# A new beginning for a two-stage attention and expert block: order of the first tiles, fillers, waits and loads

### What is the reference?

```python
# x, ctx: (4, 512, 256) float32; 16 heads of 16
def cross(query, key, value):                    # first half, biases, no mask
    q, k, v = query @ wq.T + bq, key @ wk.T + bk, value @ wv.T + bv
    attn = softmax(q_h @ k_h.T / 4)              # per head
    return concat_h(attn @ v_h)

def ffn(src):                                    # second half
    q, k, v = src @ Wq, src @ Wk_c @ Wk, src @ Wv_c @ Wv
    q, k = rope(q), rope(k)
    sa = concat_h(softmax(q_h @ k_h.T / 4) @ v_h) @ Wo
    x = rmsnorm(src + sa, norm1_w)
    shared = swiglu(x @ W_shared_in) @ W_shared_out
    h = swiglu(x @ W1_shared)
    # 2 groups of 4 experts, best group, top 2 of its experts with weights w
    routed = sum_e (h @ W2_experts[e]) * w[:, e]
    return rmsnorm(x + shared + routed, norm2_w)

x = x + tanh(g_xattn) * cross(layernorm(x), ctx, ctx)
x = x + tanh(g_ffn) * ffn(layernorm(x))
```

### What does the change do?

Only the beginning is touched.

- TensorE runs 24 products on zeros before its first real work, into a bank that is not in use.
- The value bias has a semaphore of its own. ScalarE waits for the four other bias loads only before the first key part, not before the first copy. It calls a Tanh on a constant ahead of all.
- The order for the second input is keys, first value tile, inputs turned, queries, second value tile. The value weight is turned before the second key tile.
- Three value tiles go to banks 2, 3 and 6 and not through the three rotating banks.
- The load of the first group's stack is waited for before the other groups' loads are issued.
- The second input's queries and last values are placed between the maxima at other places. The twelfth pair of maxima comes behind the first score product. VectorE and ScalarE have the second input's first value tile and query parts at other places.
- GpSimd fills the rows of ones behind the first statistics.

```diff
+FILL = 24
...
-    BEGIN = [2, 3, 6, 7, 0, 1, 4, 5, 8, 9]
+    BEGIN = [[2, 3, 6, 7, 0, 1, 4, 5, 8, 9], [2, 3, 6, 7, 8, 0, 1, 4, 5, 9]]
...
+    ASIDE = {("proj", 0, 8): 2, ("proj", 0, 9): 3, ("proj", 1, 9): 6}
...
+    SLOTS = [key for key in SLOTS if key not in ASIDE]
...
     def slot_bank(key):
-        return ps[:, SCORE_BANKS[SLOT[key] % 3], :]
+        return ps[:, ASIDE[key] if key in ASIDE else SCORE_BANKS[SLOT[key] % 3], :]
...
@@ sync
                     sp.dma_start(qs[0:STK, g], heads(scrq, NTERM, g)).then_inc(s_stk[g], 16)
+                    if n == 0 and g == 0:
+
+                        sp.wait_ge(s_stk[0], 64)
...
@@ gpsimd
-            pool.memset(stacks[96:P, 1, NG // 2:], 1.0).then_inc(s_one, 1)
-            pool.wait_ge(s_one, 1)
...
             stats(0)
+            for i in range(2):
+                pool.memset(stacks[96:P, 1, i * NG // 2:(i + 1) * NG // 2], 1.0).then_inc(s_one, 1)
+            pool.wait_ge(s_one, 2)
             stats(1)
-            pool.memset(stacks[96:P, 1, 0:NG // 2], 1.0).then_inc(s_one, 1)
-            pool.wait_ge(s_one, 2)
...
@@ scalar
-            act.dma_start(bv_bc[:], bv.unsqueeze(0).to_broadcast([P, D])).then_inc(s_wb, 16)
+            act.dma_start(bv_bc[:], bv.unsqueeze(0).to_broadcast([P, D])).then_inc(s_bv, 16)
+
+            act.wait_ge(s_pool, 1)
+            nc.scalar.activation(tg[:], mhalf[:, 0:2], ACT.Tanh)
...
                 normalise(0, 0)
                 normalise(0, 1)
+                act.wait_ge(s_wb, 16 * N_BIAS)
                 begin_parts(0, 1)
...
             def begin_second():
-                for t in BEGIN[:8]:
+                for t in BEGIN[1][:4] + BEGIN[1][5:9]:
...
-                    if t in (1, 5):
-                        first_part(1, int(t == 1))
+                    if t == 1:
+                        first_part(1, 1)
...
-            act.wait_ge(s_wb, 16 * N_BIAS)
             begin()
...
-            second_part(1, 0)
+            first_part(1, 0)
...
+                        if (gi, s) == (0, AT_COPY):
+                            second_part(1, 0)
...
@@ vector
+            V.memset(m2[:], 0.0).then_inc(s_ini, 1)
             V.memset(ps[:, 6, :], 0.0).then_inc(s_ini, 1)
...
-            V.memset(m2[:], 0.0).then_inc(s_ini, 1)
...
             weight(0, 2)
+            weight(2, 3)
             dve.wait_ge(s_wb, 16 * N_BIAS)
             begin_rest(0, 1)
             later_parts(1)
-            weight(2, 3)
             stats(1)
             begin_rest(0, 0)
             later_parts(0)
+            dve.wait_ge(s_bv, 16)
             cross_values(0, 0)
             cross_values(0, 1)
+            cross_values(1, 0)
             for q in range(LEAD):
                 row_max(q)
-                if q + 1 == PAIRS // NG:
-                    cross_values(1, 0)
+                if q == LEAD - 3:
                     cross_values(1, 1)
...
@@ tensor
             def take(key):
+                if key in ASIDE:
+                    return slot_bank(key)
...
             def begin():
-                for t in BEGIN:
+
+                pe.wait_ge(s_ini, 1)
+                for _ in range(FILL):
+                    MM(ps[:, 5, 0:2 * P], m2[:, 0, :], m2[:].rearrange("p i n -> p (i n)"), start=True, stop=True)
+                pe.wait_ge(s_id, 4)
+                for t in BEGIN[0]:
                     if t == 6:
                         turn_weight(1)
                         turn_weight(0)
-                    elif t == 0:
+                    elif t == 7:
                         turn_weight(2)
                     cross_tile(0, t)
-                for t in BEGIN[:6]:
+                for t in BEGIN[1][:5]:
                     cross_tile(1, t)
...
-            for q in range(LEAD):
+
+            second = [(cross_tile, 1, t) for t in range(CT)] + [(second_query, o, c) for o in range(2) for c in range(CT)]
+            second += [(second_value, 1, t) for t in range(2)]
+            between = {2: 2, 4: 1, 5: 1, 6: 1, 8: 1, 9: 1, 10: 1}
+            for q in range(LEAD - 1):
+                for f, a, b in second[:between.get(q, 0)]:
+                    f(a, b)
+                del second[:between.get(q, 0)]
                 if q == PAIRS // NG + 1:
                     turn_max(0)
+                if q == 0:
+
+                    emptied(("proj", 0, 9))
                 max_pair(q)
-
-                if q < 4:
-                    second_query(*divmod(q, 2))
-                elif q < 8:
-                    second_value(*divmod(q - 4, 2))
...
                         MM(take(("unit", u)), ks[:, g, h, kt * P:(kt + 1) * P], qs[:, g, h, :],
                            start=True, stop=True).then_inc(s_sT, 1)
+                        if u == 0:
+                            max_pair(LEAD - 1)
...
-N_BIAS, N_SMALL, N_LARGE, N_LATE = 5, 5, 10, 3
+N_BIAS, N_SMALL, N_LARGE, N_LATE = 4, 5, 10, 3
```

More of the change, by code:

```diff
@@ L111, in flamingo_block @@
                 hook(n, step, what, INST[n - 1][1], i)
-    BEGIN = [2, 3, 6, 7, 0, 1, 4, 5, 8, 9]
+    BEGIN = [[2, 3, 6, 7, 0, 1, 4, 5, 8, 9], [2, 3, 6, 7, 8, 0, 1, 4, 5, 9]]
     def kind_of(stage, m):
         return "fa" if stage == "fa" else "b" if m == 0 else INST[m][0]
+    ASIDE = {("proj", 0, 8): 2, ("proj", 0, 9): 3, ("proj", 1, 9): 6}
     SLOTS = []
     for m_ in range(2):
-        SLOTS.extend(("proj", m_, t_) for t_ in BEGIN)
+        SLOTS.extend(("proj", m_, t_) for t_ in BEGIN[m_])
     SLOTS.append(("turned", 0))
@@ L132, in flamingo_block @@
                 SLOTS.append(("proj" if what_ == "tile" else "fa", m_, i_))
+    STAGE = [key for key in SLOTS if key[0] in ("proj", "fa")]
+    SLOTS = [key for key in SLOTS if key not in ASIDE]
     SLOT = {key: k for k, key in enumerate(SLOTS)}
     FILLED, EMPTIED, done = {}, {}, {"A": 0, "V": 0}
-    EMPTYING = [key for key in SLOTS if key[0] == "proj" and key[1] < 2]
+    EMPTYING = [("proj", m_, t_) for m_ in range(2) for t_ in BEGIN[m_]]
     for a_ in range(NI * UNITS):
@@ L140, in flamingo_block @@
                         if what_ in ("empty", "faempty"))
-    for key in SLOTS:
-        if key[0] in ("proj", "fa"):
-            FILLED[key] = len(FILLED) + 1
+    for key in STAGE:
+        FILLED[key] = len(FILLED) + 1
     for key in EMPTYING:
@@ L349, in flamingo_block @@
         s_wb = sem("xattn_biases_loaded")
+        s_bv = sem("value_bias_loaded")
         s_hp = [sem(f"first_half_part{i}") for i in range(2)]
@@ L1443, in _ @@
             MM, TR = nc.tensor.matmul, nc.tensor.transpose
-            pe.wait_ge(s_id, 4)
             def turn_weight(j):
@@ L1623, in values @@
                 if kt == 0:
+                    if gi == 0:
+                        emptied(("proj", 1, 9))
                     ge(pe, s_oc, gi)
@@ L1633, in _ @@
             begin()
-            for q in range(LEAD):
+            second = [(cross_tile, 1, t) for t in range(CT)] + [(second_query, o, c) for o in range(2) for c in range(CT)]
[5 more added lines that the diff above has]
+                del second[:between.get(q, 0)]
                 if q == PAIRS // NG + 1:
                     turn_max(0)
+                if q == 0:
+                    emptied(("proj", 0, 9))
                 max_pair(q)
-                if q < 4:
-                    second_query(*divmod(q, 2))
-                elif q < 8:
-                    second_value(*divmod(q - 4, 2))
+            assert not second
             pe.wait_ge(s_one, 2)
```

### What does the profiler show before the change?

How to read it: one execution, slowest core, us unless ns; L and a number is a source line. 1 busy time by engine, 2 the same in 40 slices (tenths; PEclk the granted TensorE clock), 3 DMA queues, 4 the chain that set the end, 5 groups by cost and what they waited for, 6 DMA issues and landing times.

```text
span 791.8 us, 10350 instructions
## 1 busy us (share of the span) xinstructions
PE 746.5 (94%) x3510; PEld 342.7 (43%) x3510; DVE 512.4 (65%) x777; ACT 408.1 (52%) x766; POOL 225.6 (28%) x342
## 2 busy tenths in 40 slices
PE   5889999999999999999999999999999999989994
PEld 3432343243233233233323423425645755458883
DVE  2588847956978878878797798743366022623764
ACT  2437867777767767876675777683211122222000
POOL 3360222314315405304222410010105622400654
PEclk9989999999999999999999999999999999999997
DMA  7792334216215414513411341006003734000010
GB/s 233 207 256 57 81 84 144 79 32 204 63 50 164 122 41 126 141 41 94 146 43 40 125 112 47 1 2 213 0 0 125 272 115 133 0 1 1 34 41 34
DMA packets 51892, 73.31 MB, mean 93 GB/s; under 512 B 7808, under 2 KB 42880, under 8 KB 51840
## 3 DMA queue, kind: packets, MB, share of 16 engines
q1 hardware_dynamic: 47248, 63.80, 27.4%
q0 software_dynamic: 2816, 8.46, 2.8%
q10 hardware_dynamic: 1776, 0.40, 0.3%
HBM read 45.04 MB, written 27.33 MB: 91 GB/s over the span
## 4 chain that ended last, share of the span: by engine, by line
PE 75%; DVE 14%; ACT 5%; issue 3%; DMA 1%; POOL 1%; ACTq 0%; DVEq 0%; POOLq 0%
PE ps L1483 35%; PE ps L1629 12%; PE ps L1653 11%; PE ps L1603 10%; DVE negm L1136 7%; ACT hS L891 3%; PE ps L1478 2%; DVE bst L1014 2%; PE ps L1617 1%; PE ps L1542 1%; DMA bv_bc<-in_L_xattn_bv_dram 1%; PE ps L1537 1%; PE ps L1563 0%; POOL out_dram L753 0%; DVE rows L1021 0%
## 5 line engine op out<-in xcount | busy, mean ns | idle before, releaser
L1136 DVE TENSOR_REDUCE negm<-ps 128x2 f32<-128x1024 f32 x256 | 304.0, 1221 | 75.8 <-PE ps L1603 68.0
L891 ACT ACTIVATE hS<-ps 128x512 f32<-128x512 f32 x512 | 280.6, 604 | 116.2 <-PE ps L1653 114.4
L1653 PE MATMUL ps<-w 98*128 98x512 bf16 x512 | 170.6, 386 | 4.8 <-DVE qk L1069 1.9
L1603 PE MATMUL ps<-w 96*128 96x512 bf16 x512 | 154.9, 383 | 7.3 <-DVE negm L1136 6.4
L1629 PE MATMUL ps<-hS,mix 128*17 128x512 f32 x1024 | 134.7, 598 | 0.2
L1653 PEld LDWEIGHTS ps<-w 98*128 98x128 bf16 x512 | 44.0, 97 | 157.0 <-ACT hS L891 76.7
L1603 PEld LDWEIGHTS ps<-w 96*128 96x128 bf16 x512 | 47.9, 99 | 59.7 <-DVE negm L1136 13.2
L1335 DVE SCALAR_TENSOR_TENSOR ctxs<-qk,ps 128x512 f32<-128x512 f32 x32 | 22.0, 688 | 76.3 <-ACT qk L925 51.1
L925 ACT ACTIVATE qk<-ps 128x512 f32<-128x512 f32 x32 | 19.1, 597 | 82.5 <-PE ps L1483 78.6
L1483 PE MATMUL ps<-w,hS 128*128 x256 | 55.7, 379 | 2.0 <-issue 2.0
L1483 PEld LDWEIGHTS ps<-w,hS 128*128 128x128 f32 x256 | 48.6, 190 | 9.4 <-issue 2.9
(11 more groups left out here) (210 smaller groups left out, 875.5 us busy)
## 6 DMA issues: line engine op xcount, KB each, us to landing
w<-scrq SPq DMA_DIRECT2D x32, 384.0 KB, 4.5
scrk<-mix SPq DMA_DIRECT2D x24, 256.0 KB, 2.1
scrq<-mix SPq DMA_DIRECT2D x16, 384.0 KB, 3.3
scrq<-mix SPq DMA_DIRECT2D x24, 256.0 KB, 2.5
w<-scrk SPq DMA_DIRECT2D x32, 192.0 KB, 2.9
w<-scrk SPq DMA_DIRECT2D x32, 128.0 KB, 2.9
w<-in_L_ffn_W_experts_dram SPq DMA_DIRECT2D x8, 512.0 KB, 8.0
mix<-scrf SPq DMA_DIRECT2D x4, 528.0 KB, 5.5
```

What stands on the lines that cost most here:

```text
L891: nc.scalar.activation(prob[:, kt % PROB_SLOTS, s % HG, :], slot_bank(("unit", u)), ACT.Exp, scale=SC).then_inc(s_exp, 1)
L1136: V.tensor_reduce(negm[:, gi % 2, h, 2 * t2:2 * t2 + 2], ps[:, bank:bank + 2, :], AX.X, ALU.max, negate=True).then_inc(s_re, 1)
L1603: last = MM(ps[:, bank + t, :], qs[0:STK, g, h, tt * P:(tt + 1) * P], ks[0:STK, g, h, :], start=True, stop=True)
L1653: MM(take(("unit", u)), ks[:, g, h, kt * P:(kt + 1) * P], qs[:, g, h, :], start=True, stop=True).then_inc(s_sT, 1)
```

### How long did it take before?

| | us |
|---|---|
| median of three runs | 788.73 (787.22 to 789.63) |
| profiled execution: its time | 793.59 |
| profiled execution: its span | 791.8 |
| TensorE busy (products) | 746.5, 94% of the span |
| VectorE busy | 512.4, 65% |
| ScalarE busy | 408.1, 52% |
| GpSimd busy | 225.6, 28% |
| TensorE's share of the chain that ended last | 75% |
| VectorE's share of it | 14% |

### Faster or slower?

New time over old: 0.9952, so close to no change.

The changed kernel takes 785.76 us (median of 13 runs, 783.45 to 787.09); the kernel before, run beside it, takes 789.07 us (13 runs, 787.22 to 792.05). The ratio is 0.9952, with a 95% interval of 0.9937 to 0.9967: 3.3 us faster by the medians, and clearly faster, but a third of the 10 us forecast and outside the range of 774.5 to 784.

What follows compares the result with a forecast made beforehand. After 60 us, steady TensorE work closely followed by VectorE, so the first scores' start decides: about 7 us to the first maxima, 2 to 3 to the scores, about 1 from slow scores, some 10 together; 778.5 us, range 774.5 to 784.

Steps and rivals of the forecast that it cites:

- the 10 us forecast: Whole kernel: about 7 us up to the first maxima, 2 to 3 to the first scores, about 1 from slow scores.
- The value bias held the first copies: ScalarE at the start: with the value bias apart, copies start near 7 us, key products near 9.3, 3.2 us earlier.
- The fillers bring 2.9 us, by the rate of the key products: Key products: fillers put TensorE at full rate by then, eight taking 3.67 us like the queries' instead of 6.55.
- The first maxima near 30 us: First group's maxima on TensorE: start near 30 us instead of 37.25, its stack asked for near 26 instead of 31.95.
- 2 to 3 us from the first maxima to the first score: Saving on this stretch: about 14 us instead of 17, value tile no longer between the maxima, last maximum behind first score.
- its 7 us up to the first maxima: Start to first maxima: about 7 us gained by earlier copies, faster key products and the first stack's load alone on the queues.
- The danger that the prediction named for the held-back stacks: Other groups' stacks come too late for the ninth maximum, TensorE idles at half rate, all given back: 790 us.
- 1 us from the slow first scores: First scores on TensorE, 1.06 us for two, later 0.60: a part of that slowness, about 1 us, may go.

### Why was the prediction wrong?

The direction was right, and of the gain up to the first maxima most came. The prediction summed 10 us. In the trace 4.5 us arrived by ScalarE's first copy of finished values, and they stayed, since the stretch between the first and last such copy is 464.6 to 465.0 us long in every kernel tried; by the medians of 13 runs each it was 3.3 us (789.07 to 785.76). The main cause is that the 8 KB load of the turned maxima, which the first score waits for, now met 1.5 MB of bulk loads and took 5.80 us instead of 2.3; with the bulk loads issued behind it the kernel took 779.82 us, 5.9 us less.

**The value bias held the first copies: right.** The first context copy started at 6.91 us instead of 11.36, and the first key product at 8.86 us (forecast 9.3, before 12.49). With the value bias waited for as before, and all else of the change in place, that product started at 12.15 us and the kernel took 788.91 us, against 789.22 for the kernel before run beside it. The trace of that kernel, of its fastest run, shows only 1.0 us lost at the first score; where the rest of the 3.15 us goes stays open.

**The fillers bring 2.9 us, by the rate of the key products: near in size, only in part for the reason given.** The key products did take 3.5 us for all eight instead of 6.55, but without the fillers they ran as fast in one traced execution (1.96 and 1.73 us for four each) and in another only the first four were slow (3.13 and 1.73 us). What the fillers gave in both was an earlier start, by 1.2 to 1.4 us, as the transposes ahead took 1.1 us instead of 1.94. With the rows of ones filled where they were before, leaving the fillers out moved the first maxima from 29.74 to 31.95 us, 2.2 us. In the changed kernel as it stands, leaving them out changed the time by 0.3 us (785.46 against 785.76), because a cast of VectorE waited for GpSimd's fill in either case.

**The first maxima near 30 us: 31.30.** The prediction took the key parts' casts at their length before, 0.69 us. GpSimd's fill of the rows of ones now ran from 9.36 to 16.32 us, and the cast, started at 14.62, ended at 16.87. With the fill put back where it was the cast took 0.69 us, the third query part was stored at 22.51 instead of 23.82 us, the first maxima started at 29.74 us, and the kernel took 784.47 us, 1.3 us less, which is not clear of noise.

**2 to 3 us from the first maxima to the first score: the step that failed.** The prediction counted about 14 us for eight maxima at 1.24 us, the turning and the load of the rows of maxima. That leaves 4 us for the turning and the load, and nothing for what the load would run beside. The maxima took their 9.9 us and the turning 1.15, so up to the issue of this load the sum held: 11.1 us (31.30 to 42.37) against 12.9 before. But the load, 8 KB, then took 5.80 us where it had taken 2.3, and the first score, 17.1 us behind the first maxima, gained 0.1 us on this stretch. It landed together with 1.5 MB of bulk loads for the third context and the third and fourth input, which nothing needs so soon. This is the main cause of the small gain: with those three loads issued only behind it, and nothing else changed, the small load took 2.05 us, this stretch 13.4 us, the first score started at 43.55 instead of 48.42 us, and the kernel took 779.82 us, against 785.76. That is 9.4 us under the kernel before, about the gain that was forecast.

**The first group's stack loaded by itself: a help to that load, and a loss in all.** The prediction credited it in its 7 us up to the first maxima. With that wait alone taken out, the stack's query load took 4.64 us instead of 3.41 to 3.93, so the wait did help it by about 1 us; yet the kernel took 782.45 us, 3.3 us less. The DMA engines had been 0.37 busy from 28 to 32 us with the wait, and 1.02 without it, and the bulk loads behind were issued at 36.65 instead of 32.08 us. Without the wait the load of the turned maxima took 2.3 us. The danger that the prediction named for the held-back stacks, that they come too late for the ninth maximum, did not come: TensorE had work up to that product, at 40.23 us. It idled and fell to the lower clock later, for the small load of the maxima.

**1 us from the slow first scores: none of it came.** The slow stretch was there again. TensorE idled 4.7 us for the small load, and its products from 48.8 to 53.9 us took 1.06 us for two, later 0.60. The granted clock was 0.50, the lower of the two levels (1.2 GHz), from 48 to 54 us; in the kernel before it was 0.50 from 53 to 59 us. From the first score to the first copy of finished values it took 19.0 us, against 17.4 before: 1.6 us given back. Some 0.9 of it stand already at the first value product (6.8 us behind the first score, 5.9 before). That is the twelfth pair of maxima, 0.85 us at this rate, which the change moved from ahead of the first score to behind it: what that move gains at the first score is no gain at the copy, and the prediction counted it as one. Of the rest, 0.6 us lie at the setting up of weights on VectorE, which took 2.0 us beside GpSimd's constants, 1.4 before. Without the wait for the first stack the first scores ran at full rate, and this stretch took 17.45 us; there the granted clock was 0.50 to 0.52 from 32 to 35 us, during the maxima.

The terms as measured: 5.95 us at the first maxima, 0.1 us to the first score, −1.6 us to the first copy, together 4.5 us. With the three bulk loads behind the small load they are 7.06, 3.88 and −1.2 us, together 9.7 us.

### What carries over to other kernels?

When a start is moved ahead, look not only at what ran before it but at what its small, late loads will run beside: here the small load had always landed with the end of 1.5 MB of bulk traffic, and that had cost nothing only because the kernel asked for it no sooner. Put bulk loads that nobody needs yet behind the small one that the next stage waits for. Do not idle a full queue to favour one transfer unless what is queued behind it may be late: here the wait gave about 1 us and cost 3.3 in all. Moving work from ahead of a milestone to behind it moves the milestone and not the end. For a change to the first microseconds of a long kernel, compare a landmark that every execution has, with one run whose rest is untouched; one profiled execution lay 4.5 us off its kernel's median here. Even start times differ between executions: one store took from 2.35 to 3.91 us.

### What was not expected of the hardware?

- An 8 KB load on ScalarE's queue took 2.05 us with no bulk load outstanding and 5.53 to 6.42 us, in five kernels, with 1.5 MB outstanding on SyncE's queue. In those runs it landed at 47.2 to 49.2 us wherever between 40.8 and 43.7 us it was issued, about when the bulk landed. A queue of its own did not let it pass. The two times of 2.3 us (the kernel before, and the one without the wait for the first stack) are no exception, as the small load was issued there shortly before the bulk landed. The Trainium skill, in "DMA: Bandwidth & Descriptors", section "Queues, rings and completion order", says that each DMA engine takes turns between the queues it has work for, a packet at a time, and also that the write that reports a load as done lands only after every earlier write of that engine, on all its queues. By the first alone a small load would pass a long queue. These runs do not show it passing; whether its data or only its report was late they cannot tell.
- VectorE's cast of 128×1024 float32 to bf16 took 0.69 us alone and up to 2.25 us while GpSimd filled 32×4096 bf16, and its end was tied to the fill's end (16.8 to 16.9 us in four kernels), not to its own start. The subtraction behind it, with two inputs, took 1.22 us in either case, with no fill beside it.
- Without fillers TensorE's first four key products took 1.96 us in one execution (started at 10.22 us) and 3.13 us in another (started at 10.26 us) of kernels that are alike up to there but for a fill on GpSimd. The granted clock read 1.00 from 10.2 to 13.4 us in both, and also from 12.4 to 19.1 us in the kernel before, where the same products ran at half rate. In these stretches the length of equal products tells the rate, and the granted clock does not. The Trainium skill, in "TensorE: Matmul & The Clock Gate", "Part 1: The HAM clock gate", says that what TensorE runs cold varies from run to run. The two lengths agree.
